# A LoRA layer on one core: products in two banks of 512 columns, with the A columns in matmuls of their own

**Profile.** How to read it: one execution, slowest core, us unless ns; L and a number is a source line. 1 busy time by engine, 2 the same in 40 slices (tenths; PEclk the granted TensorE clock), 3 DMA queues, 4 the chain that set the end, 5 groups by cost and what they waited for, 6 DMA issues and landing times.

```text
span 795.0 us, 15213 instructions
## 1 busy us (share of the span) xinstructions
PE 782.7 (98%) x4864; PEld 780.8 (98%) x4864; DVE 536.1 (67%) x1042; ACT 226.7 (29%) x274; POOL 3.5 (0%) x12
## 2 busy tenths in 40 slices
PE   5999999999999999999999999999999999999997
PEld 5999999999999999999999999999999999999997
DVE  6876766766766767667667667667667677676663
ACT  4431331331331322322322313313313223223230
POOL 1000000000000000000000000000000000000000
PEclk9999999999999999999999999999999999999999
DMA  9675475574575664664654655755745646646522
GB/s 280 160 189 158 120 185 147 130 185 134 143 178 129 155 174 119 168 165 118 179 161 119 182 153 124 185 146 131 182 132 149 177 122 162 171 117 175 155 67 103
DMA packets 79280, 121.81 MB, mean 153 GB/s; under 512 B 10403, under 2 KB 59940, under 8 KB 79270
## 3 DMA queue, kind: packets, MB, share of 16 engines
q1 hardware_dynamic: 69762, 88.12, 47.8%
q10 hardware_dynamic: 9508, 33.57, 10.4%
HBM read 88.09 MB, written 33.55 MB: 153 GB/s over the span
## 4 chain that ended last, share of the span: by engine, by line
PE 97%; DVE 2%; DMA 0%; ACT 0%; issue 0%; ACTq 0%; DVEq 0%
PE acc L447 63%; PE acc L452 30%; PE acc L464 4%; DVE W_lo L423 0%; DMA bias_raw<-in_L_cond_b 0%; DVE B_split L416 0%; DVE x_turned L346 0%; DVE out_sb L397 0%; PE acc L473 0%; DVE x_lo L353 0%; DVE B_split L363 0%; ACT x_hi L289 0%; ACT bias_hi L319 0%; PE spare L473 0%; DVE h_turned L378 0%
## 5 line engine op out<-in xcount | busy, mean ns | idle before, releaser
L447 PE MATMUL acc<-WA_hi,x_hi 128*128 128x364 f32 (+1 forms) x1536 | 343.2, 328 | 0.4 <-DVE W_lo L423 0.4
L447 PE MATMUL acc<-WA_hi,x_lo 128*128 128x364 f32 (+1 forms) x1536 | 335.3, 323 | 0.0
L452 PE MATMUL acc<-W_lo,x_hi 128*128 128x364 f32 (+1 forms) x1536 | 328.1, 319 | 0.0
L447 PEld LDWEIGHTS acc<-WA_hi,x_hi 128*128 128x128 f32 x1536 | 261.7, 189 | 0.8 <-issue 0.8
L452 PEld LDWEIGHTS acc<-W_lo,x_hi 128*128 128x128 f32 x1536 | 259.9, 188 | 0.0
L447 PEld LDWEIGHTS acc<-WA_hi,x_lo 128*128 128x128 f32 x1536 | 256.2, 189 | 0.0
L289 ACT ACTIVATE x_hi<-x_turned 128x1024 fp32r<-128x1024 f32 x64 | 67.8, 1060 | 535.8 <-PE acc L447 526.3
L372 DVE TENSOR_REDUCE h_rows<-acc 64x16 f32<-64x32 f32 x128 | 24.2, 189 | 213.6 <-PE acc L447 211.5
L346 DVE STREAM_TRANSPOSE x_turned<-x_blk 128x1024 f32<-128x1024 f32 x64 | 143.3, 2238 | 0.0
L397 DVE TENSOR_TENSOR out_sb<-acc,x_nat 128x364 f32<-128x364 f32 (+1 forms) x192 | 86.7, 507 | 10.3 <-PE acc L464 8.1
L353 DVE TENSOR_TENSOR x_lo<-x_turned,x_hi 128x1024 fp32r<-128x1024 f32 x64 | 78.4, 1225 | 4.2 <-ACT x_hi L289 2.2
(11 more groups left out here) (21 smaller groups left out, 48.4 us busy)
## 6 DMA issues: line engine op xcount, KB each, us to landing
x_blk<-in_x SPq DMA_DIRECT2D x256, 128.0 KB, 4.3
x_nat<-in_x SPq DMA_DIRECT2D x64, 512.0 KB, 4.8
out<-out_sb ACTq DMA_DIRECT2D x63, 512.0 KB, 5.2
A_raw<-in_L_cond_lora_As SPq DMA_DIRECT2D x128, 64.0 KB, 2.5
B_raw<-in_L_cond_lora_Bs SPq DMA_DIRECT2D x128, 64.0 KB, 4.5
W_nat<-in_L_cond_W SPq DMA_DIRECT2D x8, 512.0 KB, 6.3
out<-out_sb ACTq DMA_DIRECT2D x2, 182.0 KB, 2.4
out<-out_sb ACTq DMA_DIRECT2D x1, 148.0 KB, 1.9
```

The costliest lines, as they stand in the source:

```text
L447: return pe.matmul(bank[:, at - left:at + count + right], part[:, b, t], WA_hi[:, t, W_at - left:W_at + count + right], start=(t == 0 and ...
L452: return pe.matmul(bank[:, at:at + count], x_hi[:, b, t], W_lo[:, t, first:first + count], start=False, stop=False)
```

**Old kernel.**

- time, median of 3 (lowest to highest): 799.77 us (797.55 to 799.81)
- span of the profiled execution: 795.0 us
- PE busy: 782.7 us (98%), 4,864 matmuls
- PEld (weight loads) busy: 780.8 us (98%), 4,864 loads
- DVE busy: 536.1 us (67%)
- ACT busy: 226.7 us (29%)
- granted TensorE clock: 1.000 (2.4 GHz)
- chain that ended last: PE 97%, DVE 2%

**Reference program.**

```python
# x: (128, 64, 1024) f32, slot of each batch: (128,), W: (1024, 1024), b: (1024,)
# lora_As: (32, 1024, 16), lora_Bs: (32, 16, 1024), SCALING = 2
base_out = jnp.einsum('bti,oi->bto', x, W) + b
A = lora_As[adapter_mapping]
Bm = lora_Bs[adapter_mapping]
lora_h = jnp.einsum('bti,bir->btr', x, A)
lora_out = jnp.einsum('btr,bro->bto', lora_h, Bm)
return x + (base_out + lora_out * SCALING)
```

**Change tried.** The buffer that held the high part of W with A's columns at both ends is divided into W_hi and A_split. Each tile has two banks of 512 columns, and a third one (h_acc) takes the A part. Each step is eight matmuls in place of nine, and stage 2 two in place of three. The number of columns streamed stays the same. The additions on the way out, and the stores of the last tile, go by 512 columns. In the first tile the turns of W are spread otherwise, and in the last tile both stage 2 matmuls come behind the second bank.

```diff
-    BANKS = 3
-    PLAIN = 364
-    BESIDE = O - (BANKS - 1) * PLAIN
+    BANKS = O // BANK
-    TURNS = [(2, 6), (1,), ()]
+    TURNS = [(2, 5, 7), ()]
...
-        WA_hi = sb("WA_hi", [P, KT, 2 * RR + O + 2 * RR], F32R)
+        W_hi = sb("W_hi", [P, KT, O], F32R)
+        A_split = sb("A_split", [P, 2, KT, 2 * RR], F32R)
...
+        h_acc = [psum(f"h_acc{b}") for b in range(2)]
...
-            def step(b, t, q):
-                first, count, at = PIECES[b][q]
-                bank, W_at = acc[b][q], 2 * RR + first
-                with_A = q == A_BANK[b]
-                before = with_A * (at > 0)
-                behind = with_A * (at == 0)
-                def high(part, A):
-                    left, right = before * A, behind * A
-                    return pe.matmul(bank[:, at - left:at + count + right], part[:, b, t],
-                                     WA_hi[:, t, W_at - left:W_at + count + right],
-                                     start=(t == 0 and part is x_hi), stop=(t == KT - 1 and part is x_lo))
-                def low():
-                    return pe.matmul(bank[:, at:at + count], x_hi[:, b, t], W_lo[:, t, first:first + count],
-                                     start=False, stop=False)
-                return lambda: high(x_hi, 2 * RR), low, lambda: high(x_lo, RR)
+            def products(b, t, banks=range(BANKS), with_h=True):
+                flags = dict(start=t == 0, stop=False)
+                for q in banks:
+                    pe.matmul(acc[b][q][:, :], x_hi[:, b, t], W_hi[:, t, BANK * q:BANK * (q + 1)], **flags)
+                if with_h:
+                    pe.matmul(h_acc[b][:, 0:2 * RR], x_hi[:, b, t], A_split[:, b, t, :], **flags)
+                for q in banks:
+                    pe.matmul(acc[b][q][:, :], x_hi[:, b, t], W_lo[:, t, BANK * q:BANK * (q + 1)],
+                              start=False, stop=False)
+                flags = dict(start=False, stop=t == KT - 1)
+                if with_h:
+                    pe.matmul(h_acc[b][:, 0:RR], x_lo[:, b, t], A_split[:, b, t, 0:RR],
+                              **flags)
+                for q in banks:
+                    last = pe.matmul(acc[b][q][:, :], x_lo[:, b, t], W_hi[:, t, BANK * q:BANK * (q + 1)], **flags)
+                return last
...
                 for q in banks:
-                    first, count, at = PIECES[b][q]
-                    pe.matmul(acc[b][q][:, at:at + count], hT[:, b], B_split[:, b, first:first + count],
+                    pe.matmul(acc[b][q][:, :], hT[:, b], B_split[:, b, BANK * q:BANK * (q + 1)],
                               start=False, stop=True, skip_group_check=True).then_inc(stage2_done, 1)
```

More of the change, by code:

```diff
@@ L49, in cond_resid_lora @@
     BANK = 512
-    BANKS = 3
-    PLAIN = 364
-    BESIDE = O - (BANKS - 1) * PLAIN
+    BANKS = O // BANK
     CONSTANTS = 8
     AHEAD = 5
-    TURNS = [(2, 6), (1,), ()]
+    TURNS = [(2, 5, 7), ()]
     PEELED = 3
-    assert PER == 2 and RR == Q and BESIDE % 2 == 0 and max(PLAIN, BESIDE + 2 * RR) <= BANK
+    assert PER == 2 and RR == Q and O % BANK == 0
     assert (TILES - 2 * PEELED) % 2 == 0
@@ L78, in sem @@
             return ctx.enter_context(nc.semaphore(name))
-        WA_hi = sb("WA_hi", [P, KT, 2 * RR + O + 2 * RR], F32R)
+        W_hi = sb("W_hi", [P, KT, O], F32R)
+        A_split = sb("A_split", [P, 2, KT, 2 * RR], F32R)
         W_lo = sb("W_lo", [P, KT, O], F32R)
-        A_AT = [{"lo": 0, "hi": RR}, {"hi": 2 * RR + O, "lo": 2 * RR + O + RR}]
+        A_AT = {"hi": 0, "lo": RR}
         W_nat = sb("W_nat", [P, W_CHUNKS, K])
@@ L105, in cond_resid_lora @@
         acc = [[psum(f"acc{b}{q}") for q in range(BANKS)] for b in range(2)]
+        h_acc = [psum(f"h_acc{b}") for b in range(2)]
         spare = [psum(f"spare{n}") for n in range(2)]
-        W_passes = [spare, acc[1][0:2], [acc[1][2], acc[0][2]]]
+        W_passes = [spare, acc[1], [h_acc[1], acc[0][1]]]
         PASSES = len(W_passes)
[L112 to L117, removed]
         BIAS = slice(P - Q, P - Q + 2)
@@ L175, in bank_order @@
             last = isinstance(m, int) and m == TILES - 1
-            return [2, 0, 1] if last else list(range(BANKS))
+            return [1, 0] if last else list(range(BANKS))
         def tile_of(tiles, m):
@@ L181, in A_columns, with W_part @@
         def A_columns(b, part):
-            at = A_AT[b][part]
-            return WA_hi[:, :, at:at + RR].rearrange("p t (n r) -> p t n r", n=PER)
+            at = A_AT[part]
+            return A_split[:, b, :, at:at + RR].rearrange("p t (n r) -> p t n r", n=PER)
         def A_of(b):
             return A_raw[:, b].rearrange("p n (t r) -> p t n r", t=KT)
-        def W_part(buffer, at, c, n):
-            return buffer[:, KT // 2 * n:KT // 2 * (n + 1), at + P * c:at + P * (c + 1)]
+        def W_part(buffer, c, n):
+            return buffer[:, KT // 2 * n:KT // 2 * (n + 1), P * c:P * (c + 1)]
         def W_pass(c, n):
@@ L323, in _ @@
                 for n in range(2):
-                    last = nc.scalar.activation(W_part(WA_hi, 2 * RR, c, n), W_pass(c, n), ACT.Copy)
+                    last = nc.scalar.activation(W_part(W_hi, c, n), W_pass(c, n), ACT.Copy)
                 last.then_inc(W_hi_done, 1)
@@ L330, in _ @@
             for n, q in enumerate(bank_order(last)):
-                first, count, _ = PIECES[last % 2][q]
+                part = slice(BANK * q, BANK * (q + 1))
                 act.wait_ge(out_done, last * BANKS + n + 1)
-                act.dma_start(tile_of(out_tiles, last)[:, first:first + count],
-                              out_sb[:, last % 2, first:first + count]).then_inc(out_stored[last % 2], 16)
+                act.dma_start(tile_of(out_tiles, last)[:, part],
+                              out_sb[:, last % 2, part]).then_inc(out_stored[last % 2], 16)
             act.wait_ge(out_stored[0], 16 * TILES // 2)
@@ L370, in h_split @@
                     rows = slice(T * n, T * (n + 1))
-                    parts = acc[b][A_BANK[b]][rows, H_AT[b]:H_AT[b] + 2 * RR]
+                    parts = h_acc[b][rows, 0:2 * RR]
                     nc.vector.tensor_reduce(
@@ L393, in sum_x @@
                 for n, q in enumerate(bank_order(m)):
-                    first, count, at = PIECES[b][q]
-                    part = slice(first, first + count)
+                    part = slice(BANK * q, BANK * (q + 1))
                     dve.wait_ge(stage2_done, m * BANKS + n + 1)
-                    nc.vector.tensor_tensor(out_sb[:, b, part], acc[b][q][:, at:at + count],
+                    nc.vector.tensor_tensor(out_sb[:, b, part], acc[b][q][:, :],
                                             x_nat[:, b, part], ALU.add).then_inc(out_done, 1)
@@ L422, in _ @@
                 for n in range(2):
-                    last = nc.vector.tensor_tensor(W_part(W_lo, 0, c, n), W_pass(c, n),
-                                                   W_part(WA_hi, 2 * RR, c, n).bitcast(F32), ALU.subtract)
+                    last = nc.vector.tensor_tensor(W_part(W_lo, c, n), W_pass(c, n),
+                                                   W_part(W_hi, c, n).bitcast(F32), ALU.subtract)
                 last.then_inc(W_lo_done, 1)
@@ L489, in first_tile @@
                 inputs_of(0)
-                for q, (first, count, at) in enumerate(PIECES[0]):
-                    needed = -(-(first + count) // P)
+                for q in range(BANKS):
+                    needed = BANK * (q + 1) // P
                     pe.wait_ge(W_hi_done, needed)
@@ L497, in first_tile @@
                             turned += 1
-                        for product in step(0, t, q):
-                            last = product()
+                        last = products(0, t, [q], with_h=q == 0)
                 last.then_inc(main_done, 1)
             def last_tile(m, b):
[L504 to L515, removed]
+                one, two = bank_order(m)
+                for t in range(KT):
+                    last = products(b, t, [one])
+                last.then_inc(main_done, 1)
+                stage_2(m - 1, 1 - b)
+                for t in range(KT):
+                    products(b, t, [two], with_h=False)
+                stage_2(m, b, [one, two])
             def window(m, b, pair):
@@ L527, in window @@
                 for t in range(KT):
-                    for products in zip(*[step(b, t, q) for q in range(BANKS)]):
-                        for product in products:
-                            last = product()
+                    last = products(b, t)
                     if t == KT // 2 - 1:
```

**Outcome.** Change in run time: +10.9%.

| | before | after |
|---|---|---|
| time, median of 4 runs each | 798.99 us | 884.42 us (883.22 to 887.57) |
| ratio, 95% interval | | 1.1088 (1.1064 to 1.1113) |
| span of the profiled execution | 795.0 us | 882.4 us |
| PE matmuls | 4,864 | 4,288 |
| granted TensorE clock | 1.000 | 0.998 |

The account below looks back on a forecast made before the run. TensorE's matmul stream was taken as the bound: 0.12 us more per step over 512 steps costs 63 us, stage 2 gains 1 us, the ends cost some 2 us. Predicted 862 us, range 826 to 878.

Parts of the forecast that it names:

- TensorE's stream sets the end: Whole kernel: TensorE is busy 782.7 of 795.0 us and 97% of the wait chain, so time follows the matmul stream's cost.
- A matmul of 512 columns takes 0.228 us, six 1.37: Wide matmuls of each step: 0.161 us average plus 160 more columns at 0.417 ns gives 0.228 us, six 1.37.
- A load starts when the matmul before it starts, so 32 or 64 columns can't hide it: Narrow matmuls of each step: a weight load is hidden behind 300 columns, but not behind 32 or 64.
- Either narrow matmul takes 0.10 us: Two narrow matmuls per step: 0.10 us each, from W's transposes at 101 ns apiece, making a step 1.57 us.
- Stage 2 and the two ends: 1 us less, 2 us more: Outside the steps: stage 2 gains 1 us in all; first tile's wait for W and longer last store cost 2 us.
- 830 us for loads of half the size: Narrow matmuls, in-between case: a weight load of half the size would give a kernel time of 830 us.
- The way to the other side: Loads as short as the narrow streams: step 1.44 us, kernel 796 us; faster by over 0.3% was given 0.06.

**Why the prediction had the direction right and the size wrong.**

The main cause of the 85 us: each step got two matmuls (64 and 32 columns) that are shorter than the weight load of the matmul behind them, and the wide matmul behind each waits for its weights. With half of those weights left out, behind the narrow matmuls alone, the kernel took 831.4 us in place of 884.4; with nearly as many (930) left out behind wide matmuls it took 882.6; with the narrow matmuls widened to 128 columns it took 885.0.

Point by point:

- *TensorE's stream sets the end.* It did: the chain is 97% PE before and after.
- *A matmul of 512 columns takes 0.228 us, six 1.37.* Measured 0.2275 and 1.365. The two banks do give back what was forecast: a stream of 3,168 columns in nine pieces was 1.449, and in the run without A products a step was 1.36, to which 96 columns would add 0.04. That is 0.05 us a step, 25 us over 512 steps.
- *A load starts when the matmul before it starts, so 32 or 64 columns can't hide it.* This held: with those loads halved 53 of the 85 us came back, and with loads behind wide matmuls halved only 2.
- *Either narrow matmul takes 0.10 us.* This is the step that failed. It measured 0.123 in the timeline (0.246 for a pair), and leaving the A products out of the loop gave back 0.126 for each. The step came to 1.611 us and not 1.57; the 0.04 us over 512 steps are 21 us, nearly the whole gap between the 862 us predicted and the 884.4 measured.
- *Stage 2 and the two ends: 1 us less, 2 us more.* Two matmuls of stage 2 take 0.46 us for three in 0.47. The ends cost more than 2 us in the profiled execution: PE's first product starts at 17.33 us, against 16.11, the second bank waits 1.67 us for W, and behind this wait the clock was at 1.2 GHz from 30.2 to 33.6 us (matmuls of 512 columns 0.42 us apart in place of 0.2275), which cost 1.6 us. With the narrow matmuls widened to 128 columns the same wait of 1.67 us stands, and the clock stayed at 2.4 GHz (granted 1.00). Together with the last store this is under 5 us, small beside the 21.

The sum itself is loose by 1 or 2 us: 1.57 less 1.449 over 512 steps is 62 us and not 63, and 799.8 + 63 - 1 + 2 is 864 and not 862. And 830 us for loads of half the size, close to the 831.4 measured with half loads, was only the middle between 796 and 862, so that it fits is luck.

Why 0.10 was too low: it was taken from the transposes of W in the kernel before, eight starts from 17.08 to 17.89 us, as 0.81 / 8. But the last start in that row belongs to a matmul whose weights were not there yet: its record is 0.41 us, where the like one in the stream has 0.33. These rows of PE and PEld in the kernel before, in a timeline from 17.15 us on, show it; the seven loads are those of the second transpose to the eighth:

```profile
17.09 0.86 PEld L473 LDWEIGHTS acc<-ident,W_nat 128*128 128x128 f32 x7
17.86 0.19 PEld L447 LDWEIGHTS acc<-WA_hi,x_hi 128*128 128x128 f32 x1
17.98 0.19 PEld L452 LDWEIGHTS acc<-W_lo,x_hi 128*128 128x128 f32 x1
...
18.42 0.33 PE L447 MATMUL acc<-WA_hi,x_hi 128*128 128x360 f32 x1
```

The 0.08 us belong to the transposes, and 0.89 / 8 is 0.111. The loads say the same: seven of them take from 17.09 to 17.86, 0.110 apart, so they were not spread as far as the 0.101 of the starts, as the prediction read them, but farther. The halved loads give 0.053 us for 64 weight columns (a tile went from 13.36 to 12.56 us with 15 of them), so 0.107 for 128 if a load goes by its columns. So a load is about 0.11 us, and this is half of what the 0.10 lacked. The other half, some 0.013 us, is about what a wide matmul takes on top of its columns (0.2275 less 512 columns at 0.417 ns is 0.014); that it is the same gap is likely but not shown.

"TensorE: Matmul & The Clock Gate" of the Trainium skill, section "LDWEIGHTS (loading the stationary operand)", puts a load at P/1.2 ns for P columns, by which 128 columns are an estimate of 107 ns. The 107 ns worked out from the halved loads agree.

The range (826 to 878) was too narrow at the top for the same reason: its upper end allowed for a narrow matmul of about 0.115 us, although the same rows, read with the 0.08 us, give 0.111 for a stream of short matmuls alone, without a gap to the wide ones. The way to the other side, loads as short as the narrow streams, did not occur.

**What to carry to other kernels.**

Price a matmul in a stream as the larger of its own columns and the weight load of the matmul behind it, plus a gap; here this fits pieces of 32 to 128 and of 296 to 512 columns, and nothing between was run. Fewer and wider pieces gain one gap each (0.014 us here), while a piece cut so short that the next load shows costs a whole load (about 0.11 us here). A few columns with the same weights are cheapest as part of a wider matmul, as the 64 and 32 columns of A were before. When a rate is read from starts, look at the record behind the group: a longer one than its like holds a wait that belongs to the group.

**What the runs showed of the hardware.**

- Narrow matmuls of 32, 64 and 128 columns had the same price, about 0.12 us, between wide ones: going from 64 and 32 to 128 and 128 columns moved the time from 884.4 to 885.0 us, and a tile from 13.36 to 13.39 us.
- A load that is hidden is worth nothing: halving 930 loads behind matmuls of 512 columns left a tile at 13.37 us, while halving 15 a tile behind narrow ones took it from 13.36 to 12.56 us.
- A wait for weights is not shown as PE idle time: PE stayed 98% busy, and the time is in the record of the matmul that waits (435 for 395 ns on average of both banks, 0.47 for 0.39 us for the one concerned). PEld's busy share fell from 98% to 82% although every step now waits for two loads.
